# Attention kernel: one burst fewer per head in the schedule of weighing, six score pieces at other steps

### What is the reference?

```python
# H = 32 heads of D = 32; the sequence is one row of S = 2048 tokens
scores = jnp.einsum('bqhd,bkhd->bhqk', q, k) * SCALE
scores = jnp.where(causal[None, None], scores + bias[None], -jnp.inf)     # ALiBi bias
attn = jax.nn.softmax(scores, axis=-1)
out = jnp.einsum('bhqk,bkhd->bqhd', attn, v).reshape(B, S, HIDDEN)
...
return out @ w_proj + b_proj
```

### What does the change do?

Chunk 10 (steps 28 to 30 of the head) had a burst of its own, at step 38. It now goes with chunks 11 and 12, whose burst stands at step 3 of the next head; that makes seven bursts a head instead of eight, with the same products in them. Of the 40 score pieces six stand at other steps: number 4 (counted from 0) moves from step 4 to 3, number 26 from 23 to 24, number 28 from 27 to 28, number 34 from 33 to 32, and numbers 38 and 39 from 35 to 36. As the second half's last piece moves by one step, its `turn` moves from step 38 to 39, and it then comes behind the `turn_out` of step 38 instead of ahead of it.

```diff
     BUFS = 3
-    AT = (0, 2, 2, 3, 4, 5, 5, 7, 7, 7, 9, 9, 12, 12, 13, 13, 13, 16, 16, 18,
-          19, 22, 22, 22, 23, 23, 23, 26, 27, 28, 28, 30, 30, 32, 33, 34, 34, 35, 35, 35)
-    BURSTS = ((0, 1), (2, 3), (4, 5), (6, 7), (8, 9), (10,), (11, 12), (13, 14))
+    AT = (0, 2, 2, 3, 3, 5, 5, 7, 7, 7, 9, 9, 12, 12, 13, 13, 13, 16, 16, 18, 19, 22, 22, 22, 23, 23, 24, 26,
+          28, 28, 28, 30, 30, 32, 32, 34, 34, 35, 36, 36)
+    BURSTS = ((0, 1), (2, 3), (4, 5), (6, 7), (8, 9), (10, 11, 12), (13, 14))
```

### Where does the old version spend its time?

How to read it: one execution, slowest core, us unless ns; L and a number is a source line. 1 busy time by engine, 2 the same in 40 slices (tenths; PEclk the granted TensorE clock), 3 DMA queues, 4 the chain that set the end, 5 groups by cost and what they waited for, 6 DMA issues and landing times. The chain is left out here.

```text
span 2341.6 us, 43052 instructions
## 1 busy us (share of the span) xinstructions
PE 2238.4 (96%) x15680; PEld 1617.5 (69%) x15680; DVE 1349.8 (58%) x2718; ACT 885.3 (38%) x1760; POOL 1093.5 (47%) x1107
## 2 busy tenths in 40 slices
PE   6879999999969999999999999999999799969999
PEld 5668888888855666666666666666666488858887
DVE  6842222322217877777877777777777333354553
ACT  2211111111104666666666666666666511121100
POOL 5400000000005887888888888888788532211221
PEclk9989999999987999999999999999999899979999
DMA  5532333333242322322322322312311211130000
GB/s 165 176 131 73 100 111 112 116 101 99 69 112 46 66 58 42 66 52 48 66 48 52 66 44 56 66 39 61 66 34 34 99 37 45 45 101 36 36 36 36
DMA packets 70162, 166.67 MB, mean 71 GB/s; under 512 B 10460, under 2 KB 27868, under 8 KB 63708
## 3 DMA queue, kind: packets, MB, share of 16 engines
q1 hardware_dynamic: 62952, 140.30, 22.9%
q0 software_dynamic: 7040, 24.12, 3.4%
HBM read 104.84 MB, written 59.02 MB: 70 GB/s over the span
## 5 line engine op out<-in xcount | busy, mean ns | idle before, releaser
L787 DVE TENSOR_REDUCE top<-p_s 128x1 f32<-128x512 f32 (+3 forms) x1280 | 701.1, 603 | 203.0 <-PE p_s L932 110.7
L878 ACT ACTIVATE pt<-p_t 128x512 f32<-128x512 f32 (+3 forms) x1280 | 612.6, 534 | 262.4 <-PE p_t L979 137.1
L761 POOL TENSOR_TENSOR acc<-pt 128x512 f32<-128x512 f32 (+3 forms) x416 | 473.0, 1137 | 114.5 <-ACT pt L878 114.4
L929 PE MATMUL p_s<-ks,qs 100*128 100x512 f32 (+3 forms) x1280 | 460.9, 421 | 21.4 <-DMA qs<-rows_scratch 19.9
L766 POOL TENSOR_TENSOR acc<-acc,pt 128x512 f32<-128x512 f32 (+3 forms) x384 | 422.9, 1101 | 74.6 <-ACT pt L878 51.7
L976 PE MATMUL p_t<-qs,ks 100*128 100x512 f32 (+3 forms) x1280 | 448.6, 400 | 1.2 <-ACT pt L878 0.5
L1007 PE MATMUL p_o<-pt,vs 128*32 128x256 f32 (+1 forms) x4608 | 402.2, 371 | 1.1 <-POOL acc L766 1.1
L1012 PE MATMUL p_o<-acc,ones 128*1 128x256 f32 (+1 forms) x1600 | 379.7, 374 | 0.0
L929 PEld LDWEIGHTS p_s<-ks,qs 100*128 100x128 f32 x1280 | 239.4, 197 | 120.2 <-DVE top L787 57.7
L98 PE MATMUL p_y<-xh,wq_h 128*128 128x512 f32 x768 | 302.9, 394 | 9.8 <-DVE wq_l L479 9.8
L100 PE MATMUL p_y<-xh,wq_l 128*128 128x512 f32 x768 | 300.1, 391 | 0.0
(11 more groups left out here) (157 smaller groups left out, 2999.2 us busy)
## 6 DMA issues: line engine op xcount, KB each, us to landing
qs<-qh_scratch SPq DMA_DIRECT2D x64, 256.0 KB
ks<-kh_scratch SPq DMA_DIRECT2D x64, 256.0 KB
wq_raw<-in_w_qkv POOLq DMA_DIRECT2D x24, 512.0 KB, 4.2
h_scratch<-w_row SPq DMA_DIRECT2D x16, 512.0 KB, 3.9
qh_scratch<-y_h SPq DMA_DIRECT2D x32, 256.0 KB, 2.6
ql_scratch<-y_l SPq DMA_DIRECT2D x32, 256.0 KB, 3.3
kh_scratch<-y_h SPq DMA_DIRECT2D x32, 256.0 KB, 2.6
kl_scratch<-y_l SPq DMA_DIRECT2D x32, 256.0 KB, 3.3
```

The lines of the kernel that those rows point to most:

```text
L761: two = pool.tensor_tensor(to[:, cols[1]:], tiles[0][:, cols[1]:], tiles[1][:, cols[1]:], ALU.add)
L787: dve.tensor_reduce(top[:, t, c // CHUNK:c // CHUNK + 1], p_s[buf][:, 0:width], AX_X, ALU.max).then_inc(item_used, 1)
L878: act.activation(pt[s % plan.RAW][:, c:], p_t[(N * h + s) % plan.BUFS][:, c:], ACT.Exp).then_inc(exp_done, 1)
L929: last = pe.matmul(p_s[buf][:, c - c0:c - c0 + n], qs[b][0:KR, base:base + P], ks[b][0:KR, c:c + n], start=True, stop=(c + n <= base))
```

### How fast was the old version?

| what | value |
|---|---|
| time, median of 3 runs | 2341.65 us (2340.12 to 2342.88) |
| the profiled execution: its time / its span | 2343.31 us / 2341.6 us |
| PE, PEld busy, share of the span | 96%, 69% |
| DVE, ACT, POOL busy, share of the span | 58%, 38%, 47% |
| granted TensorE clock in the attention stretches of 100 us from 900 to 1800 | 1.00 |
| DVE waits for PE's score pieces (L932, L929), 860 to 1960 us | 98.0 us and 63.9 us |
| PEld waits for DVE's maxima (before L929), same stretch | 45.1 us |

### What did the forecast say?

TensorE, busy 99.87 of 100 us, was taken to set the time; 7.4 us saved by joining bursts less 1.6 us of waiting at the turn gave 5.8 us less, 2335.9 us, range 2328 to 2345 us.

### What happened to the run time?

The kernel now needs 0.89% more time.

The kernel after takes 2360.72 us, the median of 6 runs (2357.20 to 2364.52), against 2340.08 us for the kernel before in the same session (2334.54 to 2342.88). The ratio is 1.0089, with a 95% interval from 1.0078 to 1.0099: it is slower by 20.6 us, or 0.64 us for each of the 32 heads.

The account below looks back on a forecast made before the run.

Parts of the forecast that it names:

- TensorE's time per head counts: Whole head: TensorE, busy 99.87 of 100 us, sets the time, so its time per head times 32 counts.
- joining the bursts saves 0.23 us a head: Burst of step 38: one entry (0.12 us) and one way out (0.11 us) go, 7.4 us less in all.
- TensorE would wait only 0.05 us a head at the turn: Second turn: TensorE arrives about when the maxima are ready, 0.05 us of waiting a head, 1.6 us.
- the way to the slower side: Steps 36 to 43: TensorE waits 0.5 us a head for bank or turn, about 2350 us; slower given 0.17.
- its main sum: Whole kernel: 7.4 us saved less 1.6 us of waiting at the turn, 5.8 us less, 2335.9 us.
- the other moved pieces count as nothing: Score pieces at new steps, apart from the two last: counted as nothing.
- the long burst and the late accumulator cost nothing: Step 3 burst, about 2.3 us: VectorE and ScalarE have slack; GpSimd's later chunk 10 accumulator is within its 20% slack.

Follow-up runs that it names:

- the turn covered: Kernel after with score pieces 38 and 39 back at step 35 and the second half's turn left at step 39: 2355.72 us against 2339.90 us, ratio 1.0055.

### Why was the prediction wrong?

The prediction was 2335.9 us (2328 to 2345), faster; measured were 2360.7 us, 0.9% slower.

**The main cause.** TensorE sets the time in attention, and the change made it wait for VectorE in three places of each head, 0.84 us together (0.38, 0.35 and 0.11), while the joined burst saved a net 0.17 us; 0.67 us in each of 32 heads are 21.4 us, where 20.6 us were measured. The largest is the wait for a score bank behind step 29, 0.38 us a head. It comes from one score piece, number 28, that moved by one step behind a small operation of VectorE (the negation of the maxima, L824). VectorE now comes to that operation just as GpSimd begins an add, and it is held until the add ends, 0.74 us instead of 0.25. With that piece alone put back a step earlier the kernel took 2350.7 us instead of 2360.7. With all pieces left at their new steps and GpSimd's adds for the chunk of that moment left out it took 2350.0 us, and the negation at most 0.20 us. The second is the wait at the second turn, the transpose of the second half's maxima, 0.35 us a head. The third, 0.11 us, is a wait for a score bank that begins at step 9.

**That TensorE's time per head counts: right.** The distances on its timeline, times 32, give 21.4 us where 20.6 were measured; for the joined burst alone they give 16.3 us where 16.8 were measured, for piece 28 put back 8.6 where 9.2 were, for the moved pieces alone 16.3 where 14.2 were. Each lies inside the interval of its measurement.

**That joining the bursts saves 0.23 us a head: right for the bursts themselves.** The two bursts took 2.40 us and the joined one 2.27, and one entry of 0.12 us is gone, 0.25 us together. Small losses beside it, which the prediction did not have, leave a net 0.17 us.

**That TensorE would wait only 0.05 us a head at the turn: this term was mis-sized.** It is 0.35 us in the kernel after. With the joined burst alone, and all pieces at their old steps, it is 0.70 us and the kernel took 2358.3 us against 2341.6. The short burst of chunk 10, which the change took away, was not only work: it filled the time in which VectorE reduced the last pieces and made the maxima. The prediction saw this cover and named the wait as the way to the slower side, with 0.5 us and 2350 us. But its main sum let TensorE and the maxima arrive together. Counted from the end of the burst of step 35, the maxima were finished at 2.41 us, 0.16 us later than before as the last two pieces come a step later, and the turn's load began 0.11 us behind them, at 2.52; TensorE could have begun it at about 2.17 us. In the trace the moves of pieces 38 and 39, which push the turn behind the output transposes and one step of key scores, are what gives back about half of the 0.70 us, though no run moved these two alone: from the end of the burst of step 35 to the next burst of step 7 TensorE takes 9.45 us with them, 9.79 without, and 9.27 in before. That is why the burst alone (16.8 us lost) and the moves alone (14.2 us lost) add up to more than the 20.6 us of both.

**That the other moved pieces count as nothing: this step failed.** With only the six pieces moved and the eight bursts of before the kernel took 2355.8 us against 2341.6, 14.2 us more: 0.36 us a head for piece 28, and 0.14 us ahead of the turn of step 29 (0.38 and 0.11 in the kernel after). The trace puts the latter down to piece 4, which shifts GpSimd's adds by 0.2 us and so the end of a VectorE operation with two inputs in SBUF (L801). No run moved piece 4 alone. The prediction gave no reason for this term; the only slack of VectorE that it named was the mean one, as VectorE is busy for 77 of 100 us. But the score pieces have only three banks, and what counts is when the third reduction is done, not how much is idle on average.

**That the long burst and the late accumulator cost nothing: right.** GpSimd waits up to 1.2 us a head for the accumulator (1.5 us with the burst joined and no piece moved), and in that run the stretches from step 7 to step 35 are as they were, within 0.01 us. Between the burst of step 35 and the next one of step 7 the wait at the turn, less what the burst saves, accounts for 0.45 of the 0.52 us lost.

**The hold itself.** In this kernel the traces show which operations of VectorE it hits: the reductions of the same engine hardly vary (L819 takes 0.170 to 0.178 us in before), while L801, which reads two tensors from SBUF, takes 0.29 to 1.09 us in before and 0.38 to 1.32 us in after, and L824 0.15 to 0.75 us over both kernels. Between 900 and 1800 us 201 of the 203 L801 of both kernels end 0.15 us behind a GpSimd operation that ran when they began, and L824 ends 0.02 to 0.03 us behind GpSimd's add wherever it overlaps one, while L819 took its 0.17 us just the same in the half of the cases in which GpSimd was at work. The Trainium skill, page "SBUF — State Buffer", section "Who interferes with whom", states that VectorE and GpSimd share one pair of SBUF ports as an exclusive lock held for a whole instruction, that a tensor_scalar can take it in a two-port mode, that an operation with two SBUF inputs contends with GpSimd's reads, and that a tensor_reduce never does. By that rule the traces agree on all three kinds, with the numbers just given. The saving per burst stands beside the Trainium skill, page "TensorEngine Tiling (Array Packing)", section "Key Properties", by which a change of tiling mode drains TensorE: the bursts write to column groups of 32 and the score products do not, and the 0.25 us measured for one burst less agrees with it, though no run here separates a drain from other costs of the entry.

### What carries over to other kernels?

Before a short piece of work is taken from the bottleneck engine, look at what it covers: if another engine's chain ends while it runs, and the bottleneck needs that chain next, the piece is a free filler and its removal is paid as a wait. In a schedule in which engines run in program order, a single item moved by one step can put a short operation right behind the start of another engine's long one that holds it up, as the negation here behind GpSimd's add. So compare, in the two traces, the durations of the same small operation, and look at what ends at the same moment. Price a move by the bank or buffer that is awaited next, not by the mean busy share.

### What did the runs show of the hardware?

A VectorE operation on 8 elements a partition took 0.74 us instead of 0.17 because it was issued 0.02 us behind the start of a GpSimd add of 0.73 us, and it took at most 0.20 us once that add was left out. What I had not expected was the reach of it: 0.5 us lost on an engine that is idle for a fifth of the time came out as 0.38 us on TensorE in every head, some 10 us of 2360. The other fact is the time from one engine to the next: at the second turn TensorE's weight load began 0.11 us behind the end of VectorE's L829 in the kernel after, with the burst joined alone, and with the turn covered.
